# Local attention layers: all probabilities turned as pairs of 64-row halves, the second pair behind the first scores, and the keys' prefix copied within SBUF

## The chip, the cores and the metric

The kernel runs on one core of a Trainium2 chip. Its time is the device time of one execution in microseconds. The times here are medians of runs of the same program; the profile is of one further execution.

## What is computed

The program is a small language model tower on 2 x 1024 token ids with 256 channels: an embedding with global attention, an attention with three-component "spin" terms, a feed-forward layer with fake quantisation, a recurrent mixture, and last six local layers. The change lies in the local layers alone. Each of them is, cut to what matters:

```python
qkv = x @ Wqkv                           # 16 heads of 64; x has half its channels shifted by one token
q, k = l2norm(q) * qs, l2norm(k) * ksc   # then rotary tables with a scale
sim = einsum('bhwie,bhwje->bhwij', bq, bk2) * 8.0   # window of 64 queries, 128 keys: the window before and its own
attn = softmax(where(mask, -max, sim), -1)
out = einsum('bhwij,bhwje->bhwie', attn, bv2)
x = x + out @ Wo
x = x + ffn(layernorm(x))                # 256 -> 2 x 682 (gelu gate) -> 256
```

## The kernel before

`local_layers` cuts the 2048 tokens into 16 tiles of 128, two windows each, and runs 6 layers x 16 tiles = 96 tiles as one software pipeline. In a step, each engine handles several tiles at once, each at another stage: t0 is the tile that enters, t1 to t6 those that entered one to six steps before. The first layer and the last are written out, the four between are a loop of 16 steps.

The order of work is written by hand, one `step` function per engine (SP, GpSimd, TensorE, ScalarE, VectorE). Each engine works through its list in order and waits on semaphores. What one engine hands to another is counted by semaphores such as `p_done` (TensorE has turned the probabilities) and `p_taken` (they are out of PSUM).

The eight PSUM banks are given out by tables. `W_JOBS` shares banks 0 to 3 among the wide results (projections, scores "s", feed-forward "f"). `T_JOBS` shares banks 4 to 6 among what TensorE turns: x, queries "qt", keys "kt", probabilities "p", attention output "o", normalised "xn". The jobs of a table take its banks in turn, in the order of the table, and `area_free` makes TensorE wait until the job three places ahead has been taken out. Twelve jobs on three banks give each job a fixed bank.

For one tile the local attention goes as follows. `scores` multiplies queries and keys, 64 x 64 quarters of the array at a time, for eight of the sixteen heads per call (u = 0, 1), into four banks of four heads. VectorE adds the mask and takes maxima, ScalarE takes exponentials, GpSimd multiplies by the inverse sums (`normalise_probs`, q = 0 to 3, `probs_ready`). In the next step TensorE turns the probabilities by transposes against the identity. Groups q = 0 and 1 (four heads each) are turned by `transpose_p`: four transposes of 128 x 128, one bank each, taken out by VectorE (`take_p`, q = 0) and ScalarE (`take_p`, q = 1). The eight heads of groups 2 and 3 are turned by `transpose_p_halves` as sixteen transposes of 64 rows, the upper and the lower half of the array side by side, each half into a bank of its own; VectorE's `take_p_half` takes one bank and ScalarE's the other. `weigh` then multiplies by the values.

```python
T_JOBS = [("x", 0, 0), ("qt", 0, 2), ("p", 0, 3), ("qt", 1, 2), ("kt", 1, 2), ("kt", 0, 2),
          ("p", 1, 3), ("p", 2, 3), ("p", 3, 3), ("o", 0, 3), ("o", 1, 3), ("xn", 0, 4)]
```

The turned keys of four tiles lie side by side in `kT`, behind a prefix of 64 columns that holds the last window of the four tiles before. `take_k` (ScalarE, L2629) copies a tile's keys out of PSUM; on the last tile of four it copies their last 64 columns once more into the prefix (L2631), from PSUM, before it signals `kt_taken`.

Lines named below: L2385 `project`, L2395 and L2405 `transpose_q` and `transpose_k`, L2426 `scores`, L2435 `transpose_p`, L2449 `transpose_p_halves`, L2468 `weigh`, L2503 `ffn_in`, L2518 `ffn_out`; ScalarE's L2616 `take_p`, L2621 `take_p_half`, L2668 `gelu` part 0; VectorE's L2850 `gate`, L2824 `aggregate`, L2735 `floor_squares`, L2791 `take_p`, L2796 `take_p_half`, L2830 `variance`, L2743 `cosines`, L2771 `mask_scores`; GpSimd's L2324 `invert_deviation` (rstd), L2304 `invert_norms` (the power for rinv), L2330 `normalise_probs`.

Of the kernel before, what the change touches and what calls it, by code (L numbers as in the profile page):

```python
# [1956 lines left out]
def local_layers(c, spilled, ahead):  # L1957

    nc, ins = c.nc, c.ins
    with ExitStack() as ctx:  # L1960
# [45 lines left out]
        def after_first(j):  # L2006
# [6 lines left out]
                 "h_back total out_stored").split()  # L2013
# [12 lines left out]
        p_done, p_taken = some("p_done", 3), some("p_taken", 4)  # L2026
# [8 lines left out]
        T_JOBS = [("x", 0, 0), ("qt", 0, 2), ("p", 0, 3), ("qt", 1, 2), ("kt", 1, 2), ("kt", 0, 2), ("p", 1, 3), ("p", 2, 3), ("p", 3, 3), ("o", 0, 3), ("o", 1, 3), ("xn", 0, 4)]  # L2035
# [41 lines left out]
        def score_bank(q, j):  # L2077

            return wide("s", q, j).rearrange("p (i k) -> p i k", i=4)

# [24 lines left out]
        with nc.Block() as block:  # L2105
# [258 lines left out]
            def _(pe):  # L2364
# [43 lines left out]
                def scores(tile, u):  # L2408
# [6 lines left out]
                    pe.wait_ge(qt_taken[u], n + 1)  # L2415
                    pe.sem_inc(S["pe_settled"], 1)
# [105 lines left out]
                def step(t, i, l):  # L2522
# [11 lines left out]
                    if t3:  # L2534
                        transpose_p(t3, 0)
# [10 lines left out]
                    if t3:  # L2546
                        transpose_p(t3, 1)
                    if t3:
                        transpose_p_halves(t3)
                    if t2:  # L2550
                        scores(t2, 0)
                    if t2:
                        scores(t2, 1)
# [21 lines left out]
            def _(act):  # L2575
# [37 lines left out]
                def take_p(tile, q):  # L2613
                    n, j, ly = tile
                    act.wait_ge(p_done[q], n + 1)
                    act.activation(probs[:, 4 * q:4 * q + 4, :], turned("p", q, j).rearrange("p (i k) -> p i k", i=4), ACT.Copy).then_inc(p_taken[q], 1)  # L2616

                def take_p_half(tile):
                    n, j, ly = tile
                    act.wait_ge(p_done[2], n + 1)  # L2620
                    act.activation(probs[:, 8:16, WINDOW:P], turned("p", 3, j).rearrange("p (i t) -> p i t", i=8), ACT.Copy).then_inc(p_taken[3], 1)  # L2621
# [53 lines left out]
                def step(t, i, l):  # L2675
# [37 lines left out]
                    if t3:  # L2713
                        take_p(t3, 1)
                    if t3:
                        take_p_half(t3)
# [3 lines left out]
            def _(dve):  # L2720
# [67 lines left out]
                def take_p(tile, q):  # L2788
                    n, j, ly = tile
                    dve.wait_ge(p_done[q], n + 1)  # L2790
                    dve.tensor_copy(probs[:, 4 * q:4 * q + 4, :], turned("p", q, j).rearrange("p (i k) -> p i k", i=4)).then_inc(p_taken[q], 1)  # L2791

                def take_p_half(tile):
                    n, j, ly = tile
                    dve.wait_ge(p_done[2], n + 1)
                    dve.tensor_copy(probs[:, 8:16, 0:WINDOW], turned("p", 2, j).rearrange("p (i t) -> p i t", i=8)).then_inc(p_taken[2], 1)  # L2796
# [63 lines left out]
                def step(t, i, l):  # L2860
# [15 lines left out]
                    if t3:  # L2876
                        take_p(t3, 0)
                    if t3:
                        invert_sums(t3, 2)
# [18 lines left out]
                    if t3:  # L2898
                        take_p_half(t3)
# [147 lines left out]
```

## Time and profile before

| what | us |
|---|---|
| median of 3 runs | 4010.72 (4009.77 to 4011.57) |
| the profiled execution | 4012.01 |
| its span, first to last instruction | 4010.2 |
| TensorE busy with matmuls | 3892.7 |
| VectorE busy | 3002.2 |
| ScalarE busy | 2694.0 |
| GpSimd busy | 2153.5 |

The local layers fill the span from about 1200 us to its end. In a row of a timeline the first number is the start in us from the span's start, the second how long the row lasts from the first start to the last end, then engine (PE is TensorE, PEld its weight loads, DVE VectorE, ACT ScalarE, POOL GpSimd), line, operation, the tile written and those read, the shape, and how many instructions are merged into the row. What stands in brackets is idle time of the engine ahead of it and what ended that. Matmuls overlap in the pipeline, so the spacing of starts tells what a group costs, not the sum of durations.

### The profile page before, as it was taken

How to read it: one execution, taken by the hardware profiler on the slowest of the kernel's cores; microseconds unless marked ns; L12 is line 12 of the kernel's file. 1: busy time of each engine (PE TensorE's matmuls, PEld its weight loads, DVE VectorE, ACT ScalarE, POOL GpSimd, SP SyncE). 2: the span in 40 equal slices, each digit the busy share in tenths (PEclk: the TensorE clock that was granted, in tenths of full speed). 3: DMA queues.
4: the chain of work that ended last, by engine and by line, in shares of the span. 5: the costliest groups of instructions: out<-in, count | busy, mean ns of one | idle time of the engine just before them, and what ended most of it. 6: DMA issues, size and time to landing. Idle time of an engine off the chain costs nothing.

```text
span 4010.2 us, 97419 instructions
## 1 busy us (share of the span) xinstructions
PE 3892.7 (97%) x33164; PEld 2792.5 (70%) x33164; DVE 3002.2 (75%) x5305; ACT 2694.0 (67%) x7154; POOL 2153.5 (54%) x1351
## 2 busy tenths in 40 slices
PE   8999999999689999999999999999999999999998
PEld 4666546666356777777777777777777777777777
DVE  6888558886778777777777777777777777777775
ACT  4776537766646677677767667776767767766775
POOL 2000010000138777777777777777777777776764
PEclk8999989999799999999999999999999999999999
DMA  6111042220130001110012000120011100121110
GB/s 166 44 47 42 21 126 77 58 53 21 63 125 22 19 23 43 40 43 19 23 53 55 22 17 22 54 54 19 23 45 40 46 17 22 52 55 26 24 27 20
DMA packets 103131, 177.34 MB, mean 44 GB/s; under 512 B 27140, under 2 KB 61728, under 8 KB 102560
## 3 DMA queue, kind: packets, MB, share of 16 engines
q1 hardware_dynamic: 101920, 169.54, 15.6%
q8 instruction: 253, 4.15, 0.4%
q0 software_dynamic: 768, 2.10, 0.4%
q14 instruction: 190, 1.56, 0.1%
HBM read 94.77 MB, written 23.07 MB: 29 GB/s over the span
## 4 chain that ended last, share of the span: by engine, by line
PE 69%; issue 1%; POOL 0%; ACT 0%; DVE 0%; POOLq 0%; ACTq 0%; DVEq 0%
PE PS L2385 24%; PE PS L2503 11%; PE PS L2479 8%; PE PS L2518 7%; PE PS L2468 5%; PE PS L2426 5%; PE PS L2405 2%; PE PS L2435 2%; PE PS L2395 2%; PE PS L2449 2%; PE PS L2507 1%; PE PS L2488 1%; PE PS L2371 1%; POOL rinv L2304 0%; ACT probs L2657 0%
## 5 line engine op out<-in xcount | busy, mean ns | idle before, releaser
L2385 PE MATMUL PS<-B,xT 128*128 128x512 f32 x2304 | 1055.5, 595 | 1.5 <-POOL hidden L2275 1.5
L2330 POOL TENSOR_TENSOR probs<-probs,prob_recip 128x512 f32<-128x512 f32 x384 | 569.9, 1486 | 377.8 <-DVE prob_recip L2786 377.8
L1014 DVE TENSOR_REDUCE maxima<-PS 128x1 f32<-128x512 f32 x1024 | 632.6, 681 | 110.8 <-PE PS L848 110.3
L2385 PEld LDWEIGHTS PS<-B,xT 128*128 128x128 f32 x2304 | 424.7, 191 | 383.4 <-issue 373.3
L978 ACT ACTIVATE probs<-PS 128x512 f32<-128x512 f32 x1024 | 519.9, 603 | 155.6 <-PE PS L862 155.1
L2294 POOL TENSOR_TENSOR swp<-raw,table 128x512 f32<-128x512 f32 x384 | 614.4, 1611 | 3.7 <-DVE ss L2728 3.6
L2657 ACT ACTIVATE probs<-probs,neg 128x128 f32<-128x128 f32 x1536 | 596.7, 401 | 7.3 <-DVE neg L2780 6.2
L2304 POOL TENSOR_TENSOR rinv<-ssm,power 128x32 f32<-128x32 f32 x96 | 524.2, 5460 | 3.5 <-DVE ssm L2735 2.3
L2503 PE MATMUL PS<-xnT,B 128*128 128x128 f32 x3840 | 475.6, 275 | 0.9 <-issue 0.9
L2503 PEld LDWEIGHTS PS<-xnT,B 128*128 128x128 f32 x3840 | 451.6, 192 | 2.2 <-issue 2.1
L848 PE MATMUL PS<-k_stack,q_stack 112*128 112x512 f32 (+1 forms) x1024 | 430.1, 441 | 8.3 <-PEq L715 5.5
L862 PE MATMUL PS<-q_stack,k_stack 128*128 128x512 f32 x1024 | 393.7, 415 | 2.1 <-ACT probs L978 2.1
L832 POOL COPY v_head<-B 128x256 f32 (+1 forms) x64 | 25.2, 402 | 685.1 <-PE PS L873 646.6
L2757 DVE TENSOR_TENSOR rot<-rot,rinv 128x1024 f32<-128x1024 f32 x192 | 333.5, 1737 | 27.7 <-POOL rinv L2304 27.7
L2479 PE MATMUL PS<-B,oT 128*128 128x256 f32 x1536 | 347.5, 380 | 0.6 <-DVE X L2858 0.6
L2479 PEld LDWEIGHTS PS<-B,oT 128*128 128x128 f32 x1536 | 292.2, 190 | 79.7 <-issue 44.3
L2765 DVE COPY qT<-PS 128x512 f32<-128x512 f32 x192 | 132.5, 690 | 273.5 <-PE PS L2395 273.5
L2771 DVE TENSOR_TENSOR probs<-PS,maskf 128x512 f32<-128x512 f32 x384 | 262.0, 683 | 96.1 <-PE PS L2468 95.9
L2600 ACT ACTIVATE raw<-PS 128x512 f32<-128x512 f32 x384 | 229.7, 598 | 125.4 <-PE PS L2385 110.8
L2324 POOL TENSOR_TENSOR rstd<-vare,power 128x1 f32<-128x1 f32 x96 | 137.9, 1436 | 313.7 <-DVE vare L2830 313.7
L2657 ACT ACTIVATION_READ_ACCUMULATOR probs<-probs,neg 128x1 f32 x1536 | 305.7, 199 | 0.0
L2648 ACT ACTIVATE oT<-PS 128x512 f32<-128x512 f32 x192 | 114.7, 597 | 262.8 <-PE PS L2468 262.6
(285 smaller groups left out, 7320.6 us busy)
## 6 DMA issues: line engine op xcount, KB each, us to landing
V_window<-V SPq DMA_DIRECT2D x180, 256.0 KB, 2.9
B<-in_L_ffn_Wqkv SPq DMA_DIRECT2D x18, 1024.0 KB, 5.6
B<-in_L_ffn_W SPq DMA_DIRECT2D x18, 640.0 KB, 4.7
q_stack<-spin_qk SPq DMA_DIRECT2D x128, 80.0 KB
k_stack<-spin_qk SPq DMA_DIRECT2D x128, 80.0 KB
tok_qk<-H SPq DMA_DIRECT2D x32, 256.0 KB
q_stack<-tok_qk SPq DMA_DIRECT2D x128, 64.0 KB, 2.7
k_stack<-tok_qk SPq DMA_DIRECT2D x128, 64.0 KB, 2.7
```

The lines of the kernel that those rows point to most:

```text
L848: pe.matmul(SM(r, k), qs[0:KMAX, r, q * P:(q + 1) * P], ks[0:KMAX, r, half * CH:(half + 1) * CH], start=True, stop=True).then_inc(sm_done, 1)
L862: pe.matmul(ST(r, k), ks[:, r, (k // 2) * P:(k // 2 + 1) * P], qs[:, r, (k % 2) * CH:(k % 2 + 1) * CH], start=True, stop=True).then_inc(st ...
L978: act.activation(probs[:, k // 2, (k % 2) * CH:(k % 2 + 1) * CH], ST(r, k), ACT.Exp).then_inc(exp_done, 1)
L1014: dve.tensor_reduce(maxima[:, k // 2, k % 2:k % 2 + 1], SM(r, k), AX.X, ALU.max).then_inc(sm_maxed, 1)
L2294: pool.tensor_tensor(swp[:, w, :, a:a + LD // 2], raw[:, w, :, b:b + LD // 2], table[:, j % 2, 2 + w, a:a + LD // 2].rearrange("p (o d) -> ...
L2304: pool.tensor_tensor(rinv[:, :], ssm[:, :], power[:, :], ALU.pow).then_inc(S["inv_ready"], 1)
L2330: pool.tensor_tensor(view, view, psr[:, 4 * q:4 * q + 4].rearrange("p (h o) -> p h o", o=1) .to_broadcast([P, 4, P]), ALU.mult).then_inc(p ...
L2385: mm = pe.matmul(wide(kind, half, j), xT[:, k, at:at + P], rhs, start=(k == 0), stop=(k == DC - 1))
L2479: mm = pe.matmul(ATT, oT[:, j % 2, k * P:(k + 1) * P], wo[:, k, :], start=(k == 0), stop=(k == PAIRS - 1))
L2503: mm = pe.matmul(bank[:, at * P:(at + 1) * P], w1[:, w, k, f * P:(f + 1) * P], xnT[:, k, :], start=(k == 0), stop=(k == DC - 1), skip_grou ...
L2657: ins_ = act.activation(probs[:, h, :], src, ACT.Exp, bias=neg[:, h:h + 1], accum_out=psum_[:, h:h + 1])
L2757: dve.tensor_tensor(rot[:, w, :, :], rot[:, w, :, :], rinv[:, w * LH:(w + 1) * LH].rearrange("p (h o) -> p h o", o=1).to_broadcast([P, LH, ...
```

## The change

All sixteen heads are now turned as pairs of 64-row halves. `transpose_p` is gone; `transpose_p_halves(tile, u)` turns groups 2u and 2u + 1 into the banks ("p", 2u) and ("p", 2u + 1), and is called twice: for u = 0 ahead of `scores(t2, 0)`, for u = 1 between `scores(t2, 0)` and `scores(t2, 1)`. VectorE takes the bank of the upper half of each pair, ScalarE that of the lower; VectorE's `take_p(t3, 0)` from the middle of its step is gone, and both its takes stand together behind `floor_squares`. In `T_JOBS` the four "p" follow one another. The prefix is copied by a step of its own on ScalarE, `copy_prefix`, from `kT` to `kT`, at the end of the step of each fourth tile; a semaphore `prefix_copied` is waited for ahead of the scores of the tile after it.

```diff
-        T_JOBS = [("x", 0, 0), ("qt", 0, 2), ("p", 0, 3), ("qt", 1, 2), ("kt", 1, 2), ("kt", 0, 2), ("p", 1, 3), ("p", 2, 3), ("p", 3, 3), ("o", 0, 3), ("o", 1, 3), ("xn", 0, 4)]
+        T_JOBS = [("x", 0, 0), ("qt", 0, 2), ("qt", 1, 2), ("kt", 1, 2), ("kt", 0, 2), ("p", 0, 3), ("p", 1, 3), ("p", 2, 3), ("p", 3, 3), ("o", 0, 3), ("o", 1, 3), ("xn", 0, 4)]
...
+                    if j % 4 == 0 and u == 0:
+                        wait(pe, S["prefix_copied"], prefixes(j, ly))
...
-                def transpose_p(tile, q):
-                    n, j, ly = tile
-                    area_free(pe, T_JOBS, "p", q, n, T_BANKS)
-                    bank = turned("p", q, j)
-                    pe.wait_ge(probs_ready[q], n + 1)
-                    for i in range(4):
-                        mm = pe.transpose(bank[:, i * P:(i + 1) * P], probs[:, 4 * q + i, :], c.ident[:, :])
-                    mm.then_inc(p_done[q], 1)
-
-                def transpose_p_halves(tile):
+                def transpose_p_halves(tile, u):
 
                     n, j, ly = tile
                     for v in range(2):
-                        area_free(pe, T_JOBS, "p", 2 + v, n, T_BANKS)
-                    for q in (2, 3):
+                        area_free(pe, T_JOBS, "p", 2 * u + v, n, T_BANKS)
+                    for q in (2 * u, 2 * u + 1):
                         pe.wait_ge(probs_ready[q], n + 1)
                     pe.sem_inc(S["pe_settled"], 1)
                     for i in range(8):
                         for v in range(2):
                             rows = slice(v * WINDOW, (v + 1) * WINDOW)
-                            mm = pe.transpose(turned("p", 2 + v, j)[:, i * WINDOW:(i + 1) * WINDOW], probs[rows, 8 + i, :], c.ident[rows, rows])
-                    mm.then_inc(p_done[2], 1)
+                            mm = pe.transpose(turned("p", 2 * u + v, j)[:, i * WINDOW:(i + 1) * WINDOW], probs[rows, 8 * u + i, :], c.ident[rows, rows])
+                    mm.then_inc(p_done[u], 1)
...
-                    ins_ = act.activation(kT[:, 4 * half:4 * half + 4, at:at + P], src, ACT.Copy)
-                    if j % 4 == 3:
-                        ins_ = act.activation(kT[:, 4 * half:4 * half + 4, 0:WINDOW], src[:, :, P - WINDOW:P], ACT.Copy)
-                    ins_.then_inc(kt_taken[half], 1)
+                    act.activation(kT[:, 4 * half:4 * half + 4, at:at + P], src, ACT.Copy).then_inc(kt_taken[half], 1)
+
+                def copy_prefix(tile):
+
+                    n, j, ly = tile
+                    for half in range(2):
+                        act.wait_ge(kt_taken[half], n + 1)
+                    act.activation(kT[:, :, 0:WINDOW], kT[:, :, 4 * P:4 * P + WINDOW], ACT.Copy).then_inc(S["prefix_copied"], 1)
...
-                def take_p_half(tile):
-                    n, j, ly = tile
-                    dve.wait_ge(p_done[2], n + 1)
-                    dve.tensor_copy(probs[:, 8:16, 0:WINDOW], turned("p", 2, j).rearrange("p (i t) -> p i t", i=8)).then_inc(p_taken[2], 1)
+                def take_p_half(tile, u):
+                    n, j, ly = tile
+                    dve.wait_ge(p_done[u], n + 1)
+                    dve.tensor_copy(probs[:, 8 * u:8 * u + 8, 0:WINDOW], turned("p", 2 * u, j).rearrange("p (i t) -> p i t", i=8)).then_inc(p_taken[2 * u], 1)
```

TensorE around the end of a step, in a middle layer, from the last feed-forward matmuls through the probabilities and the scores to the first weigh. Before:

```order
L2405 MATMUL PS<-ident,rot 128x128 x8
L2503 MATMUL PS<-xnT,B 128x128 x8
L2435 MATMUL PS<-ident,probs 128x128 x4
L2449 MATMUL PS<-ident,probs 128x64 x16
L2426 MATMUL PS<-kT,qT 64x128 x32
```

The same place in the changed kernel, where the lines have other numbers (L2409 turns keys, L2500 is `ffn_in`, L2446 the transposes in halves, L2432 the scores):

```order
L2409 MATMUL PS<-ident,rot 128x128 x8
L2500 MATMUL PS<-xnT,B 128x128 x8
L2446 MATMUL PS<-ident,probs 128x64 x16
L2432 MATMUL PS<-kT,qT 64x128 x16
L2446 MATMUL PS<-ident,probs 128x64 x16
L2432 MATMUL PS<-kT,qT 64x128 x16
```

The full transposes of group 1 have become sixteen halves, and the second sixteen stand between the two groups of scores. The four full transposes of group 0, earlier in the step, are gone.

VectorE in the same step, from the copy of the second half of the queries to the first masked scores. Before:

```order
L2765 COPY qT<-PS 128x512
L2728 TENSOR_REDUCE ss<-swp 128x16
L2850 SCALAR_TENSOR_TENSOR hidden<-PS,b_347,hg 128x128 x4
L2824 BN_AGGR mv<-stats 128x2
L2735 TENSOR_SCALAR ssm<-ss 128x32
L2796 COPY probs<-PS 128x8x64
L2830 TENSOR_SCALAR vare<-mv 128x1
L2743 TENSOR_TENSOR rot<-raw,table 128x1024
L2771 TENSOR_TENSOR probs<-PS,maskf 128x512
```

In the changed kernel:

```order
L2761 COPY qT<-PS 128x512
L2724 TENSOR_REDUCE ss<-swp 128x16
L2841 SCALAR_TENSOR_TENSOR hidden<-PS,b_347,hg 128x128 x4
L2815 BN_AGGR mv<-stats 128x2
L2731 TENSOR_SCALAR ssm<-ss 128x32
L2787 COPY probs<-PS 128x8x64 x2
L2821 TENSOR_SCALAR vare<-mv 128x1
L2739 TENSOR_TENSOR rot<-raw,table 128x1024
L2767 TENSOR_TENSOR probs<-PS,maskf 128x512
```

One copy of a half has become two in a row, behind the same gate, aggregate and floor; the copy of group 0 that stood earlier in the step is gone.

## Rows read from the trace of the kernel before

**Rows 1.** The page: busy time of TensorE, and the chain that ended last.
```profile
PE 3892.7 (97%) x33164; PEld 2792.5 (70%) x33164; DVE 3002.2 (75%) x5305; ACT 2694.0 (67%) x7154; POOL 2153.5 (54%) x1351
...
PE 69%; issue 1%; POOL 0%; ACT 0%; DVE 0%; POOLq 0%; ACTq 0%; DVEq 0%
```

**Rows 2.** Busy time by stretch: stretch, length, busy per engine, granted clock, DMA.
```profile
1000.00:1180.00 180.00, 127.12 (x534) 74.07 (x533) 139.53 (x254) 101.91 (x166) 38.30 (x77) 0.84 0.20 72
...
1250.00:3950.00 2700.00, 2690.49 (x24838) 2036.14 (x24834) 2034.96 (x3516) 1899.73 (x5536) 1981.64 (x1124) 1.00 0.13 34
```

**Rows 3.** TensorE's waits, 1250 to 3950 us: total us, times, longest.
```profile
PE PS L2449 <- issue: 6.3, 23, 0.3
```

**Rows 4.** Timeline of one step's end, 2496 to 2504 us, three engines.
```profile
2499.80 0.72 PE L2503 MATMUL PS<-xnT,B 128*128 128x128 f32 x5
2500.36 0.60 PE L2435 MATMUL PS<-ident,probs 128*128 128x128 f32 x4
2500.89 0.71 PE L2449 MATMUL PS<-ident,probs 64*128 64x64 f32 x16
2501.54 1.98 PE L2426 MATMUL PS<-kT,qT 64*64 64x128 f32 x64
2503.44 0.34 PE L2468 MATMUL PS<-probs,V_window 128*64 128x64 f32 x4
...
2500.72 1.13 DVE L2850 SCALAR_TENSOR_TENSOR hidden<-PS,b,hg 128x128 f32<-128x128 f32 x4 [1.00 <-PE PS L2503]
...
2501.91 0.68 DVE L2796 COPY probs<-PS 128x512 f32<-128x512 f32 x1
...
2498.96 1.14 ACT L2668 ACTIVATE hg<-PS,b 128x128 f32<-128x128 f32 x4
2499.97 0.61 ACT L2629 ACTIVATE kT<-PS 128x512 f32<-128x512 f32 x1
...
2501.00 0.60 ACT L2616 ACTIVATE probs<-PS 128x512 f32<-128x512 f32 x1 [0.41 <-PE PS L2435]
```

**Rows 5.** Timeline of TensorE earlier in a step: group 0's transposes.
```profile
2524.11 0.60 PE L2435 MATMUL PS<-ident,probs 128*128 128x128 f32 x4
2524.55 1.95 PE L2503 MATMUL PS<-xnT,B 128*128 128x128 f32 x16
```

**Rows 6.** Timeline of a step whose tile is the last of four.
```profile
2325.17 0.60 PE L2435 MATMUL PS<-ident,probs 128*128 128x128 f32 x4
2325.53 0.41 ACT L2631 ACTIVATE kT<-PS 128x256 f32<-128x256 f32 x1
...
2326.04 0.71 PE L2449 MATMUL PS<-ident,probs 64*128 64x64 f32 x16 [0.27 <-issue]
```

**Rows 7.** Timeline of TensorE, 2503.30 to 2503.46: last two quartets of scores.
```profile
2503.11 0.40 PE L2426 MATMUL PS<-kT,qT 64*64 64x128 f32 x8
```

**Rows 8.** Groups by line, 1250 to 3950 us: busy, mean ns | idle before, releasers.
```profile
L2850 DVE SCALAR_TENSOR_TENSOR hidden<-PS,b,hg 128x128 f32<-128x128 f32 x552 | 156.9, 340 | 87.9 <-PE PS L2503 86.7 <-issue 1.0
L2796 DVE COPY probs<-PS 128x512 f32<-128x512 f32 x93 | 63.6, 684 | 0.0
L2791 DVE COPY probs<-PS 128x512 f32<-128x512 f32 x92 | 63.6, 692 | 24.8 <-PE PS L2435 24.8
```

**Rows 9.** Timeline of the same step's sequel, 2502 to 2520 us, VectorE, TensorE, GpSimd.
```profile
2502.58 1.21 DVE L2743 TENSOR_TENSOR rot<-raw,table 128x1024 f32<-128x1024 f32 x1
2504.71 0.69 DVE L2771 TENSOR_TENSOR probs<-PS,maskf 128x512 f32<-128x512 f32 x1 [0.93 <-PE PS L2468]
...
2508.15 3.60 PE L2385 MATMUL PS<-B,xT 128*128 128x512 f32 x8
...
2502.82 1.39 POOL L2324 TENSOR_TENSOR rstd<-vare,power 128x1 f32<-128x1 f32 x1 [3.32 <-DVE vare L2830]
...
2505.41 5.43 POOL L2304 TENSOR_TENSOR rinv<-ssm,power 128x32 f32<-128x32 f32 x1
...
2519.18 1.93 POOL L2330 TENSOR_TENSOR probs<-probs,prob_recip 128x512 f32<-128x512 f32 x1 [1.87 <-DVE prob_recip L2786]
```

More of the change, by code:

```diff
@@ L2012, in local_layers @@
                  "sp_settled pe_settled wo_done a_ready ab_ready bn_done mv_ready var_eps rstd_ready xs_ready xn_done xn_taken w2_done y_ready "
-                 "h_back total out_stored").split()
+                 "h_back total out_stored prefix_copied").split()
         S = {n: c.sem(n) for n in names}
@@ L2025, in local_layers @@
         neg_done, exp_done, sums_ready, probs_ready = some("neg_done", 4), some("exp_done", 4), some("sums_ready", 4), some("probs_ready", 4)
-        p_done, p_taken = some("p_done", 3), some("p_taken", 4)
+        p_done, p_taken = some("p_done"), some("p_taken", 4)
         masked = some("masked", 4)
@@ L2079, in score_bank, with prefixes @@
             return wide("s", q, j).rearrange("p (i k) -> p i k", i=4)
+        def prefixes(j, ly):
+            return ly * (TILES // 4) + j // 4
         def steps(eng, step):
@@ L2533, in step @@
                         project(t1, "k", 1)
-                    if t3:
-                        transpose_p(t3, 0)
                     if t5:
@@ L2546, in step @@
                     if t3:
-                        transpose_p(t3, 1)
-                    if t3:
-                        transpose_p_halves(t3)
+                        transpose_p_halves(t3, 0)
                     if t2:
                         scores(t2, 0)
+                    if t3:
+                        transpose_p_halves(t3, 1)
                     if t2:
@@ L2611, in take_v @@
                     act.activation(V[:, j % 2, half * CH:(half + 1) * CH], wide("v", half, j), ACT.Copy).then_inc(v_taken[half], 1)
-                def take_p(tile, q):
+                def take_p_half(tile, u):
                     n, j, ly = tile
-                    act.wait_ge(p_done[q], n + 1)
-                    act.activation(probs[:, 4 * q:4 * q + 4, :], turned("p", q, j).rearrange("p (i k) -> p i k", i=4), ACT.Copy).then_inc(p_taken[q], 1)
-                def take_p_half(tile):
-                    n, j, ly = tile
-                    act.wait_ge(p_done[2], n + 1)
-                    act.activation(probs[:, 8:16, WINDOW:P], turned("p", 3, j).rearrange("p (i t) -> p i t", i=8), ACT.Copy).then_inc(p_taken[3], 1)
+                    act.wait_ge(p_done[u], n + 1)
+                    act.activation(probs[:, 8 * u:8 * u + 8, WINDOW:P], turned("p", 2 * u + 1, j).rearrange("p (i t) -> p i t", i=8), ACT.Copy).then_inc(p_taken[2 * u + 1], 1)
                 def take_k(tile, half):
@@ L2713, in step @@
                     if t3:
-                        take_p(t3, 1)
+                        take_p_half(t3, 0)
                     if t3:
-                        take_p_half(t3)
+                        take_p_half(t3, 1)
+                    if t2 and t2[1] % 4 == 3:
+                        copy_prefix(t2)
                 steps(act, step)
@@ L2786, in invert_sums, with take_p_half @@
                     dve.reciprocal(psr[:, 4 * q:4 * q + 4], psum_[:, 4 * q:4 * q + 4]).then_inc(sums_ready[q], 1)
-                def take_p(tile, q):
+                def take_p_half(tile, u):
                     n, j, ly = tile
[L2790 to L2794, printed above, removed]
-                    dve.wait_ge(p_done[2], n + 1)
-                    dve.tensor_copy(probs[:, 8:16, 0:WINDOW], turned("p", 2, j).rearrange("p (i t) -> p i t", i=8)).then_inc(p_taken[2], 1)
+                    dve.wait_ge(p_done[u], n + 1)
+                    dve.tensor_copy(probs[:, 8 * u:8 * u + 8, 0:WINDOW], turned("p", 2 * u, j).rearrange("p (i t) -> p i t", i=8)).then_inc(p_taken[2 * u], 1)
                 def residual(tile):
@@ L2876, in step @@
                     if t3:
-                        take_p(t3, 0)
-                    if t3:
                         invert_sums(t3, 2)
@@ L2898, in step @@
                     if t3:
-                        take_p_half(t3)
+                        take_p_half(t3, 0)
+                    if t3:
+                        take_p_half(t3, 1)
                     if t4:
```

## The prediction

> **What bounds the kernel now.** I read the page first: busy times, the slices, the chain of waits; then busy time by stretch, then TensorE's waits, then the timeline of one step on all engines. TensorE is busy for 97% of the span and the chain that ended last is mostly its matmuls [rows 1]. The local layers fill 1250 to 3950 us: there TensorE is busy for 2690 of 2700 us at a granted clock of 1.00 (2.4 GHz), VectorE for 2035, ScalarE for 1900 and GpSimd for 1982 [rows 2]. So the 96 tiles of this stage (L2796 runs once for each, and 93 of its copies fall into this stretch [rows 8]) are TensorE's queue, end to end: a microsecond taken from or added to that queue in each tile counts 96 times, and work of the other engines counts only where TensorE waits for it. The list of its waits is nearly empty: one kind comes back, 23 times for about 0.3 us ahead of the transposes in halves [rows 3].
>
> **The change part by part.** I call Z the moment at which TensorE comes out of ffn_in part 1: 2500.36 us in the step that I read [rows 4]. I take it for all 96 tiles; what differs in one of four is told below.
>
> *Before, Z to the first weigh:* the four full transposes of group 1 and the change of tiling take 0.53 us (2500.36 to 2500.89), the halves 0.65 (to 2501.54), both scores 1.90 (to 2503.44): 3.08 us [rows 4]. Earlier in the step stand the four full transposes of group 0, 0.44 us (2524.11 to 2524.55 [rows 5]). Together 3.52.
>
> In one tile of four the halves also wait. Their second bank is that of kt 0, which ScalarE frees only after the copy of the prefix: it ends at 2325.94 (2325.53 + 0.41), the halves start at 2326.04, 0.87 after that step's Z at 2325.17, where other steps have 0.53 [rows 6]. That is 0.34 us in 24 of 96 tiles, 0.09 on average (8 us in all). Per tile: 3.61 us.
>
> *After, TensorE alone:* change of tiling 0.09 (0.53 less the 0.44 that four full transposes take), halves of pair 0 0.65, scores 0, halves 0.65, scores 1. No row shows one score group alone. Half of 1.90 is 0.95 and is the lower bound; the last two of the sixteen quartets with the exit take 0.33 (2503.11 to 2503.44 [rows 7]), and the fourteen before take 1.57, 0.112 each, so the exit adds 0.11; 0.95 + 0.11 = 1.06 bounds it from above. I take 1.02, nearer to the upper end, since both entrance and exit are paid by each lone group. Sum: 0.09 + 0.65 + 1.02 + 0.65 + 1.02 = 3.43. Without any wait the change would bring 0.18 us per tile: 8 full transposes (0.87) become 8 pairs, but two more changes of tiling eat most of that, and half of the gain is the prefix's 0.09.
>
> *The new wait.* There are three banks for the turned operands, and the four banks of "p" now follow each other in the table. Job 8 ("p", 3) takes the bank of job 5 ("p", 0). So the second pair's transposes wait for p_taken[0], the VectorE copy of the **first** pair's half of the same tile. Before, that bank belonged to kt 0. The same page says under Gotcha 1 that different row tiles cannot write to one bank at once, which is why a pair takes two banks; no row here shows what one bank would do.
>
> When is that copy done? VectorE's order has it behind gate part 0, and the gate waits for ffn_in part 1, the work just ahead of Z: it starts at 2500.72 after 1.00 us of waiting for TensorE, then come two small ones and the copy, 2501.91 to 2502.59 [rows 4]. The copy never waits itself: its group shows 0.0 idle over 93 calls, and nearly all of the gate's idle time, 86.7 of 87.9 us, is put down to TensorE [rows 8]. So its end is Z + 2.23, tied to TensorE; removing take_p(0) from VectorE earlier in the step doesn't bring it forward, it makes the wait ahead of the gate longer. Data from the halves of pair 0 are there sooner, at Z + 0.09 + 0.65.
>
> TensorE wants to begin the second halves at Z + 0.09 + 0.65 + 1.02 = Z + 1.76. It may at Z + 2.23 plus the hand-over. The nearest row is the prefix's hand-over to the same halves, 0.10 us [rows 6]. The bounds are 0.04, from the end of the full transposes at 2500.96 to ScalarE's take at 2501.00, and 0.20, from the end of ffn_in part 1 at 2500.52 to the gate at 2500.72 [rows 4]. So Z + 2.33: **a wait of 0.57 us**. Then 0.65 + 1.02: the first weigh stands at Z + 4.00.
>
> *Sum:* 4.00 - 3.61 = +0.39 us per tile, times 96 = +37 us.
>
> *Behind the waiting instruction* on TensorE stand scores 1, both weighs and all that follows. Nothing overtakes, so the wait is paid in full. VectorE then sits in take_p_half(1) until the second halves are turned (about Z + 3.1), and the variance, the cosines (1.21 us) and the masks queue up behind it. The copy ends about 1.6 us later against Z, TensorE's weigh about 0.9 later. The first mask waited 0.93 us for weigh 0 [rows 9], so some 0.2 is left there. Even when that is used up, its reader on TensorE, the projection of v, starts at 2508.15 while the mask ends at 2505.40 [rows 9]. GpSimd's rstd waits for the variance and had 3.32 us of idle time ahead of it; it then has its 5.43 us power and three more operations ahead of the probabilities, where 1.87 us of idle time remain [rows 9]. Downstream I put at nothing; cover gone, the price is what exceeds these.
>
> *ScalarE.* take_p(1) and one half become two halves, about 0.60 us each as before. Two prefix copies of 0.39 to 0.41 us in one tile of four become one copy of twice the size, SBUF to SBUF; no row has it, the nearest is 0.61 us for as many elements from PSUM [rows 4]. Between 0.4 and 0.8 it costs nothing: the take of the second half ends at about Z + 3.8, the copy follows it, and take_o behind it waits for weigh 0, at about Z + 5.2 (4.00 and the 1.27 that the first mask comes after the first weigh [rows 4, 9]); its reader is the scores of the next step. It saves nothing more either, since the new wait ends later than the old one in those tiles.
>
> *One thing moves the wrong way.* With group 0 gone, TensorE reaches Z 0.44 us earlier against ScalarE's work. The last gelu ends at 2500.10 (1.14 us from 2498.96 [rows 4]), 0.26 ahead of Z now, so 0.18 behind Z then; the gate starts at Z + 0.36. It should still come second to TensorE's own finish, or cost up to 0.1 us (10 us in all). No DMA and no queue of SP's is moved; copies of V simply follow TensorE's weigh.
>
> **The rivals.** *No wait.* If the bank were free by Z + 1.76, only 3.43 against 3.61 would stand: -0.18 x 96 = -17 us, 3995 in the profile, 3994 as a median. For it: the halves are done early, and VectorE has 0.69 us less to do ahead of the gate [rows 8]. Against it: the gate waits for ffn_in part 1, and VectorE works in order. It decides at 0.47 us: the copy would have to end that much sooner.
>
> *The gate comes late.* If the earlier Z leaves ScalarE behind, the gate and all after it slip by 0.1 to 0.2 us: +10 to +19 us on top, 4059 to 4067. For it: the 0.26 us shrinks to a deficit of 0.18. Against it: the gate needs 0.36 us after Z anyway.
>
> *The clock.* TensorE would stand still for 0.57 us in each step. Between 1000 and 1180 us, where it is busy for 127 of 180 us, the granted clock is 0.84 [rows 2]. Each hundredth over this stage costs some 27 of its 2700 us, so a mean of 0.99 would give 4075. Against it: the whole stage reads 1.00, with the prefix's waits in it.
>
> **How the numbers follow.** The profiled execution before took 4012.0 us, its span 4010.2; the median of the runs is 4010.7. Adding 37 gives 4049 in the profile and **4048** as a median. Chances: forecast 0.80, late gate 0.09 (slower too), clock 0.02, no wait 0.06, a wait so small that nothing is left 0.03. The range takes in the hand-over (-6, +10), the lone scores (-7, +4), a late gate (+10): 4035 to 4062. Within 0.2% (8 us, about what a measurement of this kernel can tell from no change): 0.03; faster 0.06; slower 0.91.
>
> **What would show it.** In the profile after: TensorE's list of waits has a new entry ahead of the halves, about 0.5 us in nearly every tile; the halves appear twice per step with a score group after each; the gate on VectorE still waits for ffn_in, for longer; the take of the second half on VectorE waits for TensorE; the granted clock stays at 1.00. It is wrong if the second halves follow the first scores directly, or if weigh or the projections behind it begin to wait.

## The result: 1.6% slower, by more than the wait that was foreseen

| | us |
|---|---|
| before, median of 4 runs | 4011.14 (4009.77 to 4011.89) |
| after, median of 4 runs | 4076.36 (4073.41 to 4079.87) |
| ratio, 95% interval | 1.0161 [1.0148, 1.0173] |
| forecast, range | 4048, 4035 to 4062 |
| the profiled executions, before and after | 4012.01 and 4073.86 (spans 4010.2 and 4072.1) |

The direction was forecast with 0.91, and the wait is where it was expected. The size was not: the median lies 28 us above the forecast and 14 above its range. The runs of after form two groups, near 4073.6 and near 4079.4; what separates them was not found. The traces below are of 4073.86.

The page of after, against [rows 1]: TensorE's busy time barely grew, with 765 more matmuls, and its share of the chain fell from 69% to 68% while "issue" rose from 1% to 2%. The middle row is a DMA queue (packets, MB, share of 16 engines' time), for later.

```profile
PE 3899.7 (96%) x33929; PEld 2779.3 (68%) x33932; DVE 3076.2 (76%) x5305; ACT 2687.0 (66%) x7130; POOL 2120.8 (52%) x1351
...
q8 instruction: 259, 4.24, 0.4%
...
PE 68%; issue 2%; POOL 0%; ACT 0%; DVE 0%; POOLq 0%; ACTq 0%; DVEq 0%
```

Busy time in the stretch of the local layers, after, against [rows 2] (length, then PE, PEld, DVE, ACT, POOL, granted clock, DMA):

```profile
1250.00:3950.00 2700.00, 2641.97 (x25040) 1980.34 (x25039) 2065.47 (x3445) 1853.93 (x5395) 1911.80 (x1101) 1.00 0.13 33
```

TensorE now idles for 58 of 2700 us where it idled for 10, at the same clock. Its list of waits in that stretch, which had one recurring entry [rows 3] (total us, times, longest):

```profile
PE PS L2446 <- issue: 43.8, 91, 1.1
PE PS L2465 <- issue: 10.1, 14, 2.9
PE PS L2432 <- issue: 2.6, 16, 0.2
PE PS L2446 <- ACT kT L2619: 1.4, 1, 1.4
```

The first entry is the forecast wait: 91 times, 0.48 us each on average. The second is none that the prediction had: inside `weigh` (L2465), 14 times. The third stands ahead of the first scores, 16 times. The timeline of one ordinary step of after, all engines, shows the first:

```profile
2558.38 0.61 ACT L2619 ACTIVATE kT<-PS 128x512 f32<-128x512 f32 x1
...
2558.56 0.71 PE L2446 MATMUL PS<-ident,probs 64*128 64x64 f32 x16
2558.82 1.12 DVE L2841 SCALAR_TENSOR_TENSOR hidden<-PS,b,hg 128x128 f32<-128x128 f32 x4 [0.67 <-PE PS L2500]
...
2559.21 1.10 PE L2432 MATMUL PS<-kT,qT 64*64 64x128 f32 x32
...
2560.02 0.68 DVE L2787 COPY probs<-PS 128x512 f32<-128x512 f32 x1
...
2560.81 0.72 PE L2446 MATMUL PS<-ident,probs 64*128 64x64 f32 x16 [0.49 <-issue]
...
2561.45 1.10 PE L2432 MATMUL PS<-kT,qT 64*64 64x128 f32 x32
...
2561.56 0.69 DVE L2787 COPY probs<-PS 128x512 f32<-128x512 f32 x1 [0.86 <-PE PS L2446]
2562.17 0.14 DVE L2821 TENSOR_SCALAR vare<-mv 128x1 f32<-128x1 f32 x1
...
2562.39 1.47 POOL L2328 TENSOR_TENSOR rstd<-vare,power 128x1 f32<-128x1 f32 x1 [4.62 <-DVE vare L2821]
2562.49 0.34 PE L2465 MATMUL PS<-probs,V_window 128*64 128x64 f32 x4
...
2563.76 0.69 DVE L2767 TENSOR_TENSOR probs<-PS,maskf 128x512 f32<-128x512 f32 x1 [0.31 <-PE PS L2465]
```

With the 0.09 us of the change of tiling, Z is 2558.47 here. VectorE's copy of the first half ends at 2560.70, Z + 2.23; the second halves start 0.11 later; the first weigh stands at Z + 4.02.

**Where the 61.9 us of the span went.** I took the spacing of TensorE's starts, group by group, over all steps of both traces. The sum of the medians over one step is 29.073 us before, with 0.085 for the prefix's wait on average 29.158, and 29.564 after: +0.406, times 96 = +39.0. Then the steps that leave their medians:

| term | us |
|---|---|
| ordinary step, +0.406 x 96 | +39.0 |
| from first weigh to the next group, sum over the median of 2.015: 14.8 after, 1.9 before | +12.9 |
| second halves 0.5 to 0.6 later still in one step per layer, 2.8 in all; the rest in small pieces | +4.5 |
| the last tiles, where nothing fills the waits | +3.7 |
| not assigned; of this profile's 61.9, 2.9 lie ahead of the stage, which begins at 1180.2 us and not at 1177.3 | +1.8 |

In the third row, the second halves start 2.09 to 2.22 us after the first scores in the steps at 1635, 2111, 2588, 3064 and 3539 us, against 1.59 in the median: the distance is one layer, and VectorE is the one that is late. In these steps it has waited 1.75 to 1.96 us for a DMA into A ahead of the second statistics of the layer norm, and so its gate starts late (2589.01, 0.97 behind that step's Z, where 0.35 is usual). The kernel before has the same wait once a layer, and TensorE lost nothing by it. VectorE in before, then in after:

```profile
2557.00 0.29 DVE L2816 BATCH_NORM_STATS2 stats<-A 128x6 f32<-128x128 f32 x1 [1.70 <-DMA A<-A]
...
2587.08 0.29 DVE L2807 BATCH_NORM_STATS2 stats<-A 128x6 f32<-128x128 f32 x1 [1.86 <-DMA A<-A]
```

The first scores that come 0.23 us late in 16 tiles cost nothing here: the wait behind them is shorter by as much.

The stalls inside `weigh` are of another kind. TensorE's timeline in one of them, in tile 26 of after:

```profile
1996.35 0.29 PE L2465 MATMUL PS<-probs,V_window 128*64 128x64 f32 x4
1996.47 0.28 PE L2465 MATMUL PS<-probs,V 128*64 128x64 f32 x3
1997.73 0.22 PE L2465 MATMUL PS<-probs,V 128*64 128x64 f32 x1 [0.98 <-issue]
1997.73 0.34 PE L2465 MATMUL PS<-probs,V_window 128*64 128x64 f32 x4
```

In the program there is no wait between these matmuls: the stall lies after 39 of the 64 of a tile's weigh, whose operands have all been waited for. In the loop it recurs at the same matmul of the same step, in tiles 42, 58 and 74, one loop pass apart. Another recurs in tiles 19, 35, 51 and 67. So it belongs to a place in the code, not to the data. Counted in TensorE's instructions of all kinds, the distance is 4096 from tile 19 to 26, 1792 from tile 32 to 35 and 4096 from tile 35 to 42, which is 16, 7 and 16 times 256; across the loop's branch (tile 26 to 32: 3509) it is no multiple. The queue q8 of the page moved 4.24 MB in 259 packets, 16.4 KB each; shared among TensorE's 67,861 matmuls and loads that is 62.5 bytes each, so a packet holds about 256 of them. The DMA queues from 1994.5 to 1998 us have just one such packet; its record runs from 1994.92 to 1996.23:

```profile
q8 instruction: 1, 0.02, 2.3%
```

What TensorE waits for there can be read from the times of these packets. From the stall of tile 19 to that of tile 26 there are 17 ends of blocks of 256 instructions, both stalls included, and q8 has 17 packets, one for each. Fourteen of the fifteen ends between them TensorE crosses 3.07 to 21.2 us after the packet's record has ended, without a stall. At the other, in tile 23's weigh, it does so 1.40 us after and loses 0.22; at the two stalls it goes on 1.24 and 1.50 us after. All 14 gaps of 0.26 us and more inside the weighs of after end 1.24 to 1.58 us behind the end of the last packet's record, though they last from 0.26 to 2.88 us.

The Trainium skill, "Runtime: NRT & Kernel Launch", section "Instruction fetch mechanics", says that an engine's program is brought in by its own DMA queue in blocks of 16 KiB, 256 instructions, ahead of use, and that crossing a block's end is mostly hidden. The packet's 16.4 KB agree with the block. That it is hidden holds for the kernel before (1.9 us in 96 tiles) and not for this one (14.8).

### The profile page after: what moved, and what is told of

It is laid out like the page before. It is cut to its first block, busy times and chain, and to the rows that moved or that the text cites. A ratio compares the mean times of both kernels' runs of the same rounds, so it can differ in the third digit from the quotient of the medians.

```text
span 4072.1 us, 98995 instructions
## 1 busy us (share of the span) xinstructions
PE 3899.7 (96%) x33929; PEld 2779.3 (68%) x33932; DVE 3076.2 (76%) x5305; ACT 2687.0 (66%) x7130; POOL 2120.8 (52%) x1351
## 3 DMA queue, kind: packets, MB, share of 16 engines
q8 instruction: 259, 4.24, 0.4%
q14 instruction: 190, 1.56, 0.1%
## 4 chain that ended last, share of the span: by engine, by line
PE 68%; issue 2%; POOL 0%; ACT 0%; DVE 0%; POOLq 0%; ACTq 0%; DVEq 0%
PE PS L2389 24%; PE PS L2500 10%; PE PS L2476 8%; PE PS L2515 7%; PE PS L2432 5%; PE PS L2465 5%; PE PS L2446 3%; PE PS L2409 2%; PE PS L2399 2%; PE PS L2504 1%; PE PS L2485 0%; PE PS L2375 0%; POOL rinv L2308 0%; ACT probs L2651 0%; POOL swp L2298 0%
## 5 line engine op out<-in xcount | busy, mean ns | idle before, releaser
L2298 POOL TENSOR_TENSOR swp<-raw,table 128x512 f32<-128x512 f32 x384 | 584.5, 1533 | 2.5 <-DVE ss L2724 2.4
L2500 PEld LDWEIGHTS PS<-xnT,B 128*128 128x128 f32 x3840 | 459.9, 192 | 46.2 <-issue 46.1
L2500 PE MATMUL PS<-xnT,B 128*128 128x128 f32 x3840 | 476.3, 276 | 0.9 <-issue 0.9
L2739 DVE TENSOR_TENSOR rot<-raw,table 128x1024 f32<-128x1024 f32 x192 | 288.3, 1502 | 0.0
```

Source lines behind the costliest of these rows:

```text
L2298: pool.tensor_tensor(swp[:, w, :, a:a + LD // 2], raw[:, w, :, b:b + LD // 2], table[:, j % 2, 2 + w, a:a + LD // 2].rearrange("p (o d) -> ...
L2500: mm = pe.matmul(bank[:, at * P:(at + 1) * P], w1[:, w, k, f * P:(f + 1) * P], xnT[:, k, :], start=(k == 0), stop=(k == DC - 1), skip_grou ...
```

## The experiments

**One: the banks exchanged.** In the table the lower half of the second pair now takes the bank of the first pair's lower half, which ScalarE frees early, and no longer that of the upper half, which VectorE frees.

```diff
-        T_JOBS = [..., ("p", 0, 3), ("p", 1, 3), ("p", 2, 3), ("p", 3, 3), ...]
+        T_JOBS = [..., ("p", 1, 3), ("p", 0, 3), ("p", 2, 3), ("p", 3, 3), ...]
```

> The changed kernel with ("p", 1) and ("p", 0) exchanged in T_JOBS, nothing else: the second pair's lower half now takes the bank that ScalarE empties (take_p_half(0), done some 1.45 us after ffn_in part 1) and not the one that VectorE empties (2.23). Theory A (the wait is for VectorE's copy, through the bank): the second halves follow scores 0 after 1.03 us instead of 1.59, the step falls from 29.57 to about 29.01 us, -54 us: about 4022 if the irregular stalls of TensorE inside the weigh groups stay (14 us), 4005 or below if they come from the wait and go with it. Rival B (the second halves wait for something else, the probabilities or the change of tiling): the 1.59 stays and the time is that of the changed kernel, 4075.

Measured: 4023.80 (4020.11 to 4029.14), ratio 1.0033 [1.0019, 1.0047]. Its waits of TensorE, 1250 to 3950 us, and TensorE's timeline in one step:

```profile
PE PS L2465 <- issue: 10.2, 13, 3.2
PE PS L2432 <- issue: 3.0, 16, 0.3
PE PS L2446 <- ACT kT L2619: 1.4, 1, 1.4
```

```profile
2534.22 0.71 PE L2446 MATMUL PS<-ident,probs 64*128 64x64 f32 x16
2534.87 1.10 PE L2432 MATMUL PS<-kT,qT 64*64 64x128 f32 x32
2535.91 0.71 PE L2446 MATMUL PS<-ident,probs 64*128 64x64 f32 x16
2536.55 1.10 PE L2432 MATMUL PS<-kT,qT 64*64 64x128 f32 x32
2537.58 0.34 PE L2465 MATMUL PS<-probs,V_window 128*64 128x64 f32 x4
```

The second halves follow the scores at once, and 53 of the 65 us are gone with one exchange in a table: the bank was the cause of the wait. A step takes 29.005 us now, 0.153 less than before; the prediction priced this case at 0.18 less and the kernel at 3994. The time is not there: the stalls in weigh are as large as in after (15.1 us), and the late first scores, which the wait had covered, cost 5.9 us. Together that is some 19 of the 27 us that are missing against a step 0.153 shorter; the rest was not assigned.

**Two: VectorE takes the first half ahead of the gate.**

```diff
+                    if t3:
+                        take_p_half(t3, 0)
                     if t5:
                         gate(t5, 0)
...
-                    if t3:
-                        take_p_half(t3, 0)
```

> The changed kernel with VectorE's copy of the first pair's half moved ahead of the gate of part 0; banks as in the changed kernel. Theory A (the copy is late because of its place behind the gate): it can start when the first halves are turned, 0.9 us after ffn_in part 1, ends at 1.6, and the wait ahead of the second halves all but goes (1.03 to 1.10 us from scores 0 instead of 1.59); the gate comes some 1.2 us later, which VectorE's idle time takes up. 4005 to 4025. Rival C (VectorE is now so full that any place of the two copies costs TensorE the same): the wait appears elsewhere, at the masks or the projection of v, and the time stays above 4050.

Measured: 4057.57 (4056.56 to 4059.37), 1.0115 [1.0098, 1.0132], above the 4005 to 4025 that I expected and in the range of rival C, though the new wait stands elsewhere. Its waits of TensorE and the timeline of one step:

```profile
PE PS L2432 <- issue: 22.8, 91, 0.3
PE PS L2465 <- issue: 17.7, 16, 2.9
```

```profile
2552.31 0.69 DVE L2787 COPY probs<-PS 128x512 f32<-128x512 f32 x1 [1.26 <-PE PS L2446]
2552.92 1.12 DVE L2841 SCALAR_TENSOR_TENSOR hidden<-PS,b,hg 128x128 f32<-128x128 f32 x4
2553.13 0.71 PE L2446 MATMUL PS<-ident,probs 64*128 64x64 f32 x16
...
2554.13 1.10 PE L2432 MATMUL PS<-kT,qT 64*64 64x128 f32 x32 [0.29 <-issue]
```

The second halves wait no more, but the scores behind them do: the last wide bank of the scores is that of ffn_in part 1, which the gate frees, and the gate now starts 1.2 us later, behind the copy (1.56 us after Z, not 0.35). From second halves to second scores it takes 0.998 us in the median, not 0.645: +0.353 x 96 = 34 us. Of VectorE's two pieces, whichever comes second holds TensorE up. The stalls in weigh were the largest of all here, 23.2 us.

**Three: the prefix part alone**, on the kernel before: the copy within SBUF, and the wait of the change ahead of the first scores.

```diff
-                    if j % 4 == 3:
-                        ins_ = act.activation(kT[:, 4 * half:4 * half + 4, 0:WINDOW], src[:, :, P - WINDOW:P], ACT.Copy)
...
+                    if t2 and t2[1] % 4 == 3:
+                        copy_prefix(t2)
```

> The kernel before with the prefix's part alone: copied from kT to kT by a step of its own at the end of ScalarE's list. Theory: the 24 waits of 0.34 us ahead of the halves go, -8 us: 4002 to 4004. Rival: the copy moves the wait, or the wait for the new semaphore ahead of the scores costs what is saved: 4009 to 4013.

Measured: 4003.91 (4002.42 to 4005.95), 0.9981 [0.9972, 0.9991]. The 23 waits of [rows 3] are gone from TensorE's list:

```profile
PE PS L2474 <- issue: 1.8, 2, 1.2
PE PS L2441 <- POOL probs L2334: 1.5, 1, 1.5
PE PS L2399 <- DVE rot L2769: 0.8, 1, 0.8
```

So this half of the change brings its 8 us, and the other half costs some 72. No other kernel here is faster.

**Four: 64 semaphore increments on TensorE ahead of the first step**, in after. They shift all later code against the ends of the packets.

```diff
+                for _ in range(64):
+                    pe.sem_inc(S["pe_settled"], 1)
                 steps(pe, step)
```

> The changed kernel with 64 semaphore increments on TensorE ahead of its first step, so that every later instruction of TensorE stands 64 places further in its program; order, data and waits are the same. Theory D (the irregular stalls of TensorE inside the weigh groups, 16 of them, 14.7 us in all, are waits for instructions: they come at the same steps of the loop each time it runs): they fall on other steps, and their number and sum change by more than a third, up or down; the wait ahead of the second halves stays at 0.56 us per step; time anywhere from 4058 to 4085. Rival E (they are waits for data, V's copies or weights): same steps, same sum, within 2 us of the changed kernel.

Measured: 4077.93 (4074.20 to 4083.74), 1.0166 [1.0149, 1.0183]. The wait for the bank is the same; the stalls moved to other places of the step and of weigh (in the loop to its tiles 25, 41, 57, 73 and 31, 47), which speaks for the code's address and against operands. Their sum stayed near: 12.5 us against 14.8, less of a change than expected. The time itself says little, since the increments delay the first weigh by 8.6 us (1240.9 against 1232.3).

```profile
PE PS L2446 <- issue: 43.1, 90, 1.1
PE PS L2465 <- issue: 7.5, 13, 1.0
```

**Five and six: the kernel before with 64 and with 160 such increments.** Is it the address alone, and was before only lucky?

> The kernel before with 64 semaphore increments on TensorE ahead of its first step; nothing else. Theory D1 (stalls for instructions inside the weigh groups depend only on where the 256-instruction packets of TensorE's program end, and the kernel before was lucky): several stalls of 0.3 to 1.4 us appear in the weigh groups, 5 to 20 us in all, 4016 to 4032. Theory D2 (they need the changed order, with waits and two more groups between the scores): at most the two or three that the kernel before has, 4009 to 4016.

Measured: 4021.22 (4018.25 to 4022.42), 1.0022 [1.0013, 1.0032].

> The same with 160 increments, a second position of the packets. D1: 4016 to 4032, at other steps than with 64. D2: 4009 to 4018.

Measured: 4035.24 (4033.66 to 4035.84), 1.0059 [1.0042, 1.0076]. The first time lies in the range that I gave for stalls, the second above both ranges, but the reason is a dull one: the increments themselves delay the stage. The first weigh starts at 1237.0 and 1251.3 us, 1229.1 in before. The loop behind it shows no stalls to speak of: from tile 16 to tile 80 it takes 1866.43 and 1867.85 us, 1866.28 in before, and the weighs exceed their median by 0.3 and 1.7 us. At these two shifts the code does not bring the stalls into before.

**Seven: the prefix's wait ahead of the others** in the first scores, on the kernel of experiment one.

```diff
+                    if j % 4 == 0 and u == 0:
+                        wait(pe, S["prefix_copied"], prefixes(j, ly))
                     for w in range(2):
                         area_free(pe, W_JOBS, "s", 2 * u + w, n, W_BANKS)
...
-                    if j % 4 == 0 and u == 0:
-                        wait(pe, S["prefix_copied"], prefixes(j, ly))
```

> The exchanged banks, and the wait for the prefix moved ahead of the other waits of the first scores. Theory: the 0.23 us that the first scores come late in 16 tiles of the loop (5.9 us in all groups ahead of them) is work on the registers for this wait, done after the wait for the turned keys instead of ahead of it; it goes, -3 to -6 us against the exchanged banks: 4018 to 4021. Rival: they are late because the keys themselves come late; nothing changes, 4024.

Measured: 4021.47 (4019.96 to 4022.32), 1.0023 [1.0013, 1.0032]. The first scores now come 0.14 us late in 23 tiles, where it was 0.23 in 16. Over 93 tiles the spacing from the first halves to the first scores sums to 65.1 us, 66.1 in experiment one: 1 us of the 3 to 6 expected. The medians of the times differ by 2.3 us, less than the spread of experiment one's runs, so they decide nothing.

**Eight: halves for all, but early.** The first pair is turned where group 0 was, apart from the second, so that no run of short matmuls grows; the prefix as in experiment three. The table of banks and the takes are put in the order that goes with it. TensorE's part of the edit, against the kernel before:

```diff
-                        transpose_p(t3, 0)
+                        transpose_p_halves(t3, 0)
...
-                        transpose_p(t3, 1)
-                    if t3:
-                        transpose_p_halves(t3)
+                        transpose_p_halves(t3, 1)
```

> All heads turned as pairs of halves and the prefix copied within SBUF, but the first pair stands where the full transposes of group 0 stood (between the projection of k and ffn_in part 0), the second ahead of both scores; banks in the order x, qt0, p0, p1, qt1, kt1, kt0, p2, p3, so that none of the four waits for a copy of the same tile made just before. Per tile: 8 full transposes (0.87 us) become one more group of halves with entrance and exit, 0.69, so -0.19 x 96 = -18 us, and -8 us for the prefix: 3985 to 3990 if the stalls for instructions stay out; 3997 to 4005 if they come as in the changed kernel. Rival: ScalarE's take, now in the middle of its list, delays the gelu and the keys by 0.6 us, and the scores wait for the keys: 4000 to 4015.

Measured: 4004.84 (4002.05 to 4007.53), 0.9983 [0.9974, 0.9993]: not below the prefix alone, and well above what I expected. TensorE's timeline at the lone group:

```profile
2517.77 1.88 PE L2389 MATMUL PS<-B,xT 128*128 128x512 f32 x4
2519.58 0.71 PE L2446 MATMUL PS<-ident,probs 64*128 64x64 f32 x16
2520.22 2.05 PE L2500 MATMUL PS<-xnT,B 128*128 128x128 f32 x16
```

Sixteen halves take 0.641 us, but the medians also have 0.094 more on the work ahead of them and 0.101 more on the work behind: 0.836, against 0.874 for the eight full transposes that they replace. I had counted the entrance and left out the exit. Pairs of halves gain 0.04 us a tile where they stand alone, 4 us in all, which these times cannot tell from nothing.

**Nine: ffn_out between the second scores and the first weigh**, on the kernel of experiment one. The run of short instructions (halves, scores, halves, scores, weigh: 160 matmuls and as many weight loads, 320 in all) is cut by twelve long matmuls. In before the run is halves, scores, weigh: 288.

```diff
+                    if t5:
+                        ffn_out(t5)
                     if t3:
                         weigh(t3, 0)
                     if t3:
                         weigh(t3, 1)
-                    if t5:
-                        ffn_out(t5)
```

> The exchanged banks, and ffn_out (12 long matmuls, 24 instructions in 2.69 us) moved from behind the weigh groups to between scores 1 and weigh 0, so that the run of short instructions (halves, scores, halves, scores, weigh: 320 in some 5.5 us) is cut in two. One more change of tiling per step, 0.10 to 0.15 us, +10 to +14 us. Theory F (TensorE runs out of instructions because this run is one group of halves longer than before): the stalls inside the weigh groups, 15 us with the exchanged banks, all but go, and the time is about that of the exchanged banks, 4018 to 4024, by a loss and a gain of the same size that the trace tells apart. Rival: the stalls stay where the packets end, in the weigh groups, 12 us or more, and the time is 4033 to 4040.

Measured: 4026.97 (4024.34 to 4029.99), 1.0040 [1.0025, 1.0054]. The stalls are gone; the groups of weigh by line show idle time 0.0 in this kernel:

```profile
L2465 PE MATMUL PS<-probs,V_window 128*64 128x64 f32 x2976 | 183.2, 225 | 0.0
...
L2465 PE MATMUL PS<-probs,V 128*64 128x64 f32 x2976 | 178.7, 222 | 0.0
```

The same groups in after:

```profile
L2465 PE MATMUL PS<-probs,V_window 128*64 128x64 f32 x2912 | 182.2, 226 | 1.4 <-issue 1.4
L2465 PE MATMUL PS<-probs,V 128*64 128x64 f32 x2912 | 178.3, 223 | 8.8 <-issue 8.8
```

But the cut adds changes of tiling, 0.198 us a step, +19 us (10 to 14 expected), against some 15 saved: nothing is won. The time went up by 3 us, near what these two give, and lies above the 4018 to 4024 that I gave.

**Ten: ffn_out in the wait**, between the first scores and the second halves of after.

```diff
                     if t2:
                         scores(t2, 0)
+                    if t5:
+                        ffn_out(t5)
                     if t3:
                         transpose_p_halves(t3, 1)
...
-                    if t5:
-                        ffn_out(t5)
```

> The changed kernel with its own banks, and ffn_out moved between scores 0 and the second halves, where TensorE waits for VectorE's copy: its gate is done by 1.5 us after ffn_in part 1, the first scores end at 1.77. Theory A: the wait of 0.56 us per step disappears behind 2.69 us of other work, -54 us, less one more change of tiling, +10 to +14 us, less the stalls inside weigh if the cut in the run of short instructions removes them, -14 us: 4018 to 4037. Rival: the second halves still wait (for something that ends later than the copy), 4065 or more.

Measured: 4032.17 (4031.94 to 4035.03), 1.0051 [1.0034, 1.0068], in the range given. Real work covers the wait for the bank, and the cut removes the stalls with it (weighs 1.9 us over their median). TensorE's waits:

```profile
PE PS L2432 <- issue: 3.0, 17, 0.2
PE PS L2515 <- issue: 1.5, 5, 0.4
...
PE PS L2465 <- issue: 0.5, 1, 0.5
```

All kernels by their excess in weigh (from the first weigh to the next group, over the median of 2.015 us):

| short instructions in a run | kernels and us |
|---|---|
| 288, as before | before 1.9, with 64 increments 0.3, with 160 1.7, prefix alone 2.7, halves early 0.6 |
| 320 in one piece | after 14.8, with 64 increments 12.5, banks exchanged 15.1, copy first 23.2, prefix's wait first 14.0 |
| 320, cut by ffn_out | ahead of weigh 0.6, ahead of the second halves 1.9 |

That the long run in one piece is what the stalls need is shown by this table. That TensorE stands there for its own program rests on the places (no wait in the code, fixed matmuls of the loop, multiples of 256, moved by increments) and on the packets: one for each block, and the same 1.24 to 1.58 us from the end of a packet's record to the end of each stall. In after an ordinary packet's record mostly starts 150 to 280 instructions ahead of the end of the code that TensorE has, that of a stalled one 80 to 130 ahead, and in the longest stall 0. Why it starts late stays open.

## Why the prediction was wrong in size

- **The bound** held: TensorE's queue, at a granted clock of 1.00. The rival on the clock did not come.
- **The wait** held in place, cause and size. VectorE's copy at Z + 2.23 (forecast 2.23), hand-over 0.11 (0.10), wait 0.56 in the median (0.57), first weigh at Z + 4.01 by the medians (4.00), +0.406 a step (+0.39). Experiment one shows the cause.
- **The lone scores** held: 1.035 and 1.034 us (1.02, between 0.95 and 1.06).
- **The step that failed** is the sum: "I take it for all 96 tiles" and "Downstream I put at nothing". The ordinary step times 96 gave 39 us of the 61.9; the rest lies in steps that are not ordinary. The largest term, 12.9 us, is the stalls in weigh, where TensorE waits for its own instructions. None of the waits and engines that the prediction weighed is involved in them. The text had named the sign itself ("if weigh or the projections behind it begin to wait") without a price. The other two, VectorE's lateness once a layer (under 0.6 us each) and the drain, had no row looked up for them: I read three steps, all from the middle of a layer, and VectorE's wait for the DMA into A stands in the trace of before.
- **The range** took in only errors of the one term, about 0.14 us a tile each way. Its upper end is the hand-over and the lone scores alone (+10, +4); with the late gate that it claims to hold it would be 4072, which is still below the 4076.36 measured. Any other terms of over 14 us together had to fall outside.
- **The rival without a wait** was mis-sized in the same way: its step was right to 0.03 us and its time, 3994, was 30 us too low (experiment one, 4023.80).
- **VectorE's wait ahead of gate part 0** got shorter, 0.67 us against 1.00 [rows 4], where I expected it longer. The 0.69 us of the removed copy turned up earlier in the step as idle time, ahead of another piece of the gate and of the sums of squares, as VectorE's timeline of after shows:

```profile
2525.30 0.60 DVE L2841 SCALAR_TENSOR_TENSOR hidden<-PS,b,hg 128x128 f32<-128x128 f32 x2 [0.89 <-issue]
...
2527.40 1.22 DVE L2724 TENSOR_REDUCE ss<-swp 128x16 f32<-128x1024 f32 x1 [0.33 <-ACT swp L2596]
2529.26 0.87 DVE L2841 SCALAR_TENSOR_TENSOR hidden<-PS,b,hg 128x128 f32<-128x128 f32 x3 [0.64 <-PE PS L2500]
```

- **The late gate** did not come: ScalarE's gelu ended close to Z, and the gate started at Z + 0.35 (0.36).
- **Slack downstream**: the first mask still waits 0.31 us (0.2 foreseen), and rstd has more idle time ahead of it, 4.62 us against 3.32 [rows 9]. Neither delays TensorE in an ordinary step.
- **The prefix** held: 0.62 us for the copy in SBUF (0.4 to 0.8 given), and 8 us where it is alone. What I had missed is that its wait makes the first scores 0.23 us late in 16 tiles; in after the wait for the bank absorbs it, and in experiments three and eight it does not come.

## What to carry to other kernels

A wait for a PSUM bank is found in the table that gives out the banks: ask for each job whose take it waits for, and what that engine does first; an exchange of two entries was worth 53 us here. A step's price times the number of steps was 39 of 62 us here: look up the steps at the edges of layers and of the pipeline, where covers differ. Where a long run of short matmuls grows, look in the trace for idle time between matmuls that have no wait between them, and set it beside the times of the instruction packets.

## What was not expected of the hardware

- TensorE can stand still for 0.1 to 5.1 us at fixed places of its own program in a run of 320 short instructions: 12.5 to 23.2 us in 96 runs. With runs of 288, or cut by twelve long matmuls, it was 0.3 to 2.7 us. The stalls of after end 1.24 to 1.58 us behind the end of an instruction packet's record.
- Sixteen 64-row transposes between full-array work cost 0.836 us with entrance and exit, eight full ones 0.874.
- A semaphore increment on TensorE's queue takes 0.151 us in the traces of experiments four to six, from one to the next; 64 of them moved the first weigh by 7.9 us and 160 by 22.2.
- In the loop, where the wait for the prefix takes its value from a register, it delayed the first scores of 16 tiles by 0.23 us when it stood behind their other waits. Ahead of them it cost 0.14 us, in 23 tiles, in the loop or not. In experiments three and eight the same wait behind the others cost nothing that the trace shows; what makes the difference was not tried.
